# Raw weight loads ahead of step 0, shifted q/k and v projections, two interleaved units, a last unit in token halves

**Profiler page.** How to read it: one execution, slowest core, us unless ns; L and a number is a source line. 1 busy time by engine, 2 the same in 40 slices (tenths; PEclk the granted TensorE clock), 3 DMA queues, 4 the chain that set the end, 5 groups by cost and what they waited for, 6 DMA issues and landing times.

```text
span 1403.7 us, 21130 instructions
## 1 busy us (share of the span) xinstructions
PE 1329.7 (95%) x7352; PEld 1031.1 (73%) x7352; DVE 674.4 (48%) x1358; ACT 608.1 (43%) x1770; POOL 400.7 (29%) x459
## 2 busy tenths in 40 slices
PE   5687889999999999999999999999999999999997
PEld 3444667767767767767767767788888888888886
DVE  4467764665664664664665763511223133233222
ACT  2455654553554554454455551523333333333321
POOL 1454475443343343353352241400001011011000
PEclk7789999999999999999999999999999999999999
DMA  6564379678578578488479647672122121121100
GB/s 189 137 194 122 102 252 314 233 221 253 185 228 262 166 244 262 158 243 268 152 228 299 231 143 263 237 250 90 38 68 62 44 68 46 60 68 38 53 31 15
DMA packets 90138, 228.82 MB, mean 163 GB/s; under 512 B 11312, under 2 KB 20144, under 8 KB 89904
## 3 DMA queue, kind: packets, MB, share of 16 engines
q1 hardware_dynamic: 90032, 227.47, 51.7%
HBM read 156.12 MB, written 62.91 MB: 156 GB/s over the span
## 4 chain that ended last, share of the span: by engine, by line
PE 84%; POOL 4%; DVE 3%; ACT 3%; DMA 2%; issue 2%; SPq 2%; DVEq 0%; ACTq 0%; POOLq 0%
PE bank L679 35%; PE bank L760 25%; PE bank L738 6%; PE bank L605 4%; PE bank L591 3%; PE bank L618 3%; PE bank L517 2%; PE bank L537 2%; PE bank L526 1%; ACT prob L802 1%; DMA qk_d<-rope_q 1%; PE bank L686 1%; POOL rope_q L1198 1%; POOL ring_lo L1215 1%; POOL rope_p L1190 1%
## 5 line engine op out<-in xcount | busy, mean ns | idle before, releaser
L679 PE MATMUL bank<-h_hi,ring_hi 128*128 128x512 f32 x512 | 207.5, 405 | 11.4 <-POOL h_lo L1209 9.1
L1242 POOL TENSOR_TENSOR prob<-prob,inv 128x512 f32<-128x512 f32 x128 | 133.0, 1041 | 262.4 <-DVE inv L985 262.4
L679 PE MATMUL bank<-h_lo,ring_hi 128*128 128x512 f32 x512 | 200.7, 392 | 0.0
L679 PE MATMUL bank<-h_hi,ring_lo 128*128 128x512 f32 x512 | 200.3, 391 | 0.0
L760 PE MATMUL bank<-h_hi,wh_hi 128*128 128x512 f32 x512 | 200.0, 391 | 0.0
L760 PE MATMUL bank<-h_lo,wh_hi 128*128 128x512 f32 x512 | 199.9, 390 | 0.0
L760 PE MATMUL bank<-h_hi,wh_lo 128*128 128x512 f32 x512 | 199.2, 389 | 0.0
L802 ACT ACTIVATE prob<-merged_s,low 128x128 f32<-128x128 f32 x512 | 198.6, 399 | 0.2 <-DVE low L965 0.2
L1169 DVE TENSOR_TENSOR h_lo<-h_s,h_hi 128x512 fp32r<-128x512 f32 x64 | 44.3, 692 | 313.8 <-ACT h_hi L928 313.8
L975 DVE COPY_PREDICATED probT<-lower_s,bank 128x512 f32<-128x512 uint8 x128 | 93.8, 733 | 184.9 <-PE bank L605 184.9
L792 ACT ACTIVATE merged_s<-bank 128x256 f32<-128x256 f32 x192 | 63.0, 380 | 274.3 <-PE bank L591 274.1
(11 more groups left out here) (115 smaller groups left out, 2533.0 us busy)
## 6 DMA issues: line engine op xcount, KB each, us to landing
ring_hi<-w_hi_d SPq DMA_DIRECT2D x84, 512.0 KB, 4.5
ring_lo<-w_lo_d SPq DMA_DIRECT2D x84, 512.0 KB, 5.9
qk_s<-qk_d SPq DMA_DIRECT2D x128, 192.0 KB, 6.0
h_d<-h_s SPq DMA_DIRECT2D x64, 256.0 KB, 5.2
h_in<-h_d SPq DMA_DIRECT2D x64, 256.0 KB, 2.8
qk_d<-qk_hi SPq DMA_DIRECT2D x16, 512.0 KB, 6.3
qk_d<-qk_hi SPq DMA_DIRECT2D x32, 256.0 KB, 6.6
qk_d<-rope_q SPq DMA_DIRECT2D x32, 256.0 KB, 4.2
```

The lines of the kernel that those rows point to most:

```text
L679: mm = pe.matmul(acc[:, :], w, a, start=(first and n == 0), stop=(last and n == 2))
L1242: pool.tensor_tensor(p[:], p[:], inv[T % 2][:].unsqueeze(2).broadcast_to([P, GH, P]), ALU.mult).then_inc(prob_ready, 1)
```

**Timings so far.**

| | before |
|---|---|
| median of 3 runs | 1406.62 us (1405.85 to 1408.24) |
| the profiled execution, its own time | 1405.49 us |
| its span | 1403.7 us |
| PE busy | 1329.7 us (95%) |
| DVE, ACT, POOL busy | 674.4, 608.1, 400.7 us |

**Reference program.**

```python
def attention(x, Wqkv, Wout):          # x: 8 x 512 x 256
    q, k, v = split(x @ Wqkv, 3)       # 16 heads of 16
    q, k = rope(q), rope(k)
    s = q @ k.T / sqrt(16)             # keys at most 127 behind the query
    return softmax(masked(s)) @ v @ Wout

def ffn(x):
    h = silu(x @ w1.T * w1_s) * (x @ w2.T * w2_s)
    h = gelu(h @ h1.T * h1_s)          # exact gelu
    h = gelu(h @ h2.T * h2_s)
    return h @ w3.T * w3_s

x = layernorm(x + attention(x, Wqkv, Wout))
x = layernorm(x + ffn(x))
```

**Change tried.**

- The raw loads of the first three ring slots are issued before step 0; their splits are at steps 4, 7 and 10 (before: 3, 6 and 9) and their stores at 5, 8 and 11 (before: 4, 7 and 10).
- The q/k projections go from steps 5, 7, 12, 13 (of 16) to 7, 8, 13, 14, the second v projection from 8 to 5, the split of x from 15 to 16, and the loads of q/k with them. The high part of q/k is stored with two transfers in place of three, with the same bytes.
- The first two h1 units are interleaved: pieces 0 to 2 of unit 0, pieces 0 to 2 of unit 1, piece 3 of unit 0, piece 3 of unit 1. The load of ring slot 7 and the copy of the first unit come one step later.
- The scaling and splitting of w3 and the loads of h1 come later, and the low half of the first h1 split moves from behind the steps into them.
- The last h2 unit of the last sequence runs in two halves of 256 tokens, in banks 1 and 2, with w3 between and behind them.

```diff
@@ -37,15 +37,16 @@
 
-QK_A = (5 - 16, 12 - 16)
-QK_B = (7 - 16, 13 - 16)
-V_STEP = (3 - 16, 8 - 16)
+QK_A = (7 - 16, 13 - 16)
+QK_B = (8 - 16, 14 - 16)
+V_STEP = (3 - 16, 5 - 16)
 HEAD_STEP = (7, 11, 15, 19)
...
 LOAD_X = 10
-SPLIT_X = 15 - 32
-QK_LOAD = (12 - 16, 13 - 16, 2, 4)
+SPLIT_X = 16 - 32
+QK_LOAD = (13 - 16, 13 - 16, 3, 4)
+QK_STORES = 4 * 16
 
@@ -62,15 +63,20 @@
 HIGH_STEP = {1: (0,), 2: (1,), 3: (2, 3), 4: (4, 5), 5: (6,), 6: (7,)}
-H1_STEP = (7, 8, 10, 11, 12, 14, 15, 16)
+H1_STEP = (8, 8, 10, 11, 12, 14, 15, 16)
+H_FIRST = ((0, 0), (0, 1), (0, 2), (1, 0), (1, 1), (1, 2), (0, 3), (1, 3))
 SLOTS = 12
...
 SLOT_COLS = 4 * 2 * P
+SLOT_STEP = (-2, -1, 0, 2, 3, 4, 6, 8, 8, 10, 11, 12)
+RAW_STEP = (3, 6, 9) + tuple(FFN_AT + (4 * j - 6) // 3 for j in range(NRING, SLOTS))
 STEP_END = FFN_AT + 16 * NB + 1
...
 W3_STEP = 16 * NB + 6
-H1_LOAD = 16 * NB + 9
+W3_SPLIT = 16 * NB + 22
+H1_LOAD = 16 * NB + 13
 FIRST_ROPE = (1, 2)
+HALVES = (slice(0, TB // 2), slice(TB // 2, TB))
 WO_STEP = 6
@@ -303,10 +309,6 @@
 
-        def raw_step(j):
-
-            return 2 + 3 * j - FFN_AT if j < NRING else (4 * j - 6) // 3
-
@@ -329,9 +331,10 @@
                         sp.wait_ge(qk_in[g % NQK], 64 * (g // NQK + 1))
-                sp.dma_start(rows_d[hf][:, 0], qk_hi[:].bitcast(F32)).then_inc(qk_out, 16)
-                sp.dma_start(rows_d[hf][0:64, 1], qk_hi[0:64].bitcast(F32)).then_inc(qk_out, 16)
-                sp.dma_start(rows_d[hf][64:128, 2], qk_hi[64:128].bitcast(F32)).then_inc(qk_out, 16)
+                for rows, parts in ((slice(0, 64), slice(0, 2)), (slice(64, 128), slice(0, 3, 2))):
+                    sp.dma_start(rows_d[hf][rows, parts],
+                                 qk_hi[rows].bitcast(F32).unsqueeze(1).broadcast_to([64, 2, 2, TB])
+                                 ).then_inc(qk_out, 16)
 
@@ -342,7 +345,7 @@
                 g, hf = 4 * b + hg, hg // 2
-                sp.wait_ge(qk_out, 80 * (2 * b + hf + 1))
+                sp.wait_ge(qk_out, QK_STORES * (2 * b + hf + 1))
                 wait_count(sp, score_done, 8 * (g - 2))
@@ -416,6 +419,8 @@
             load_qk(0, 1)
+            for j in range(NRING):
+                load_weights(0, j)
 
@@ -423,7 +428,7 @@
                 if m == 3:
-                    sp.wait_ge(qk_out, 80 * 2 * NB)
+                    sp.wait_ge(qk_out, QK_STORES * 2 * NB)
                 if m == 4:
@@ -432,12 +437,12 @@
                 for j in range(SLOTS):
-                    b = ffn_block(T, (4 * j - 6) // 3)
+                    b = ffn_block(T, SLOT_STEP[j])
                     if b is not None and b > 0:
                         load_weights(b, j)
-                    if T == FFN_AT + raw_step(j):
+                    if j >= NRING and T == RAW_STEP[j]:
                         load_weights(0, j)
-                    if T == FFN_AT + raw_step(j) + 2:
+                    if T == RAW_STEP[j] + 2:
                         store_weights(j)
@@ -653,12 +658,14 @@
 
-                idx = q if q < GLU_UNITS else GLU_UNITS + (q - GLU_UNITS) // 4
-                j = q // 4
-                part = 0 if q < GLU_UNITS else q % 4
+                if q < GLU_UNITS:
+                    idx, part, j = q, 0, q // 4
+                else:
+                    h, part = H_FIRST[q - GLU_UNITS] if q < GLU_UNITS + 8 else divmod(q - GLU_UNITS, 4)
+                    idx, j = GLU_UNITS + h, GLU_UNITS // 4 + h
                 if q == 0:
                     pe.wait_ge(bx_ready, KD * (b + 1))
-                if q % 4 == 0:
+                if (q % 4 if q < GLU_UNITS else part) == 0:
                     ring_ready(b, j)
@@ -728,8 +735,11 @@
 
+                halved = b == NB - 1 and m == KH - 1
                 pe.wait_ge(h2_split, KH * b + m + 1)
                 for t in range(NT):
+                    if halved and t == 2:
+                        pe.wait_ge(h2_split, KH * NB + 1)
                     if m == 0 and t % 2 == 0:
@@ -742,6 +752,16 @@
 
+            def second(b, m, acc, tok):
+
+                for k in range(KH):
+                    if m == 0:
+                        pe.wait_ge(h1_split, KH * b + k + 1)
+                    for n, (w, a) in enumerate(passes(wh2_hi[m][:, k * P:(k + 1) * P], wh2_lo[m][:, k * P:(k + 1) * P],
+                                                      h1_hi[b % 2][:, k, tok], h1_lo[b % 2][:, k, tok])):
+                        mm = pe.matmul(acc[:, tok], w, a, start=(k == 0 and n == 0), stop=(k == KH - 1 and n == 2))
+                mm.then_inc(h2_mm, 1)
+
@@ -751,22 +771,19 @@
                         pe.wait_ge(h2_ready, KH * b + m - 1)
-                    for k in range(KH):
-                        if m == 0:
-                            pe.wait_ge(h1_split, KH * b + k + 1)
-                        for n, (w, a) in enumerate(passes(wh2_hi[m][:, k * P:(k + 1) * P],
-                                                          wh2_lo[m][:, k * P:(k + 1) * P],
-                                                          h1_hi[b % 2][:, k, :], h1_lo[b % 2][:, k, :])):
-                            mm = pe.matmul(ps_ffn[m % 2][:, :], w, a, start=(k == 0 and n == 0),
-                                           stop=(k == KH - 1 and n == 2))
-                    mm.then_inc(h2_mm, 1)
+                    if b == NB - 1 and m == KH - 1:
+                        second(b, m, ps_ffn[1], HALVES[0])
+                        third(b, m - 1)
+                        second(b, m, ps_ffn[2], HALVES[1])
+                        third(b, m)
+                        continue
+                    second(b, m, ps_ffn[m % 2], slice(0, TB))
                     if b == 0 and m == 1:
...
                         third(b - 1, KH - 1)
-            third(NB - 1, KH - 1)
 
@@ -781,7 +798,7 @@
                 act.wait_ge(rope_sum, n + 1)
-                wait_count(act, qk_out, 80 * n)
+                wait_count(act, qk_out, QK_STORES * n)
                 act.activation(qk_hi[:], rope_p[:], ACT.Copy).then_inc(qk_high, 1)
@@ -899,7 +916,7 @@
                 for j in range(SLOTS):
-                    if T == FFN_AT + raw_step(j) + 1:
+                    if T == RAW_STEP[j] + 1:
                         weight_top(j)
@@ -911,14 +928,14 @@
                     act.activation(wh2_hi[m][:], wh2_raw[m][:], ACT.Copy).then_inc(wc_hi, 1)
-                if T == W3_STEP + 2:
+                if T == W3_SPLIT:
                     act.wait_ge(w3_scaled, 1)
...
             for b in range(NB):
-                for m in range(KH):
+                for m in range(KH if b < NB - 1 else KH - 1):
                     act.wait_ge(h2_mm, KH * b + m + 1)
@@ -928,6 +945,14 @@
                         split_h1(b + 1, m)
+            act.wait_ge(h2_split, KH * NB - 2)
+            act.wait_ge(w3_done, KH * NB - 2)
+            for half in range(2):
+                act.wait_ge(h2_mm, KH * NB + half)
+                act.activation(h2_s[1][:, HALVES[half]], ps_ffn[1 + half][:, HALVES[half]], ACT.Gelu,
+                               scale=sh2_s[:, KH - 1:KH]).then_inc(h2_ready, 1)
+                act.wait_ge(h2_ready, KH * NB + half)
+                act.activation(h2_hi[1][:, HALVES[half]], h2_s[1][:, HALVES[half]], ACT.Copy).then_inc(h2_hi_ready, 1)
 
@@ -936,7 +961,7 @@
                 wait_count(dve, qk_low, n)
-                wait_count(dve, qk_out, 80 * n)
+                wait_count(dve, qk_out, QK_STORES * n)
                 dve.tensor_tensor(rope_p[:, 0, :], src[:, :], cos_s[:], ALU.mult)
@@ -1044,6 +1069,12 @@
+
+            def split_h1(b, k):
+
+                dve.wait_ge(h1_hi_ready, KH * b + k + 1)
+                dve.tensor_tensor(h1_lo[b % 2][:, k, :], h1_in[k % 4][:], h1_hi[b % 2][:, k, :].bitcast(F32),
+                                  ALU.subtract).then_inc(h1_split, 1)
 
@@ -1140,15 +1171,11 @@
                                       ALU.subtract).then_inc(wc_split, 1)
-                if T == W3_STEP + 2:
+                if H1_LOAD + 1 <= T < H1_LOAD + 1 + KH:
+                    split_h1(0, T - H1_LOAD - 1)
+                if T == W3_SPLIT:
                     dve.wait_ge(wc_hi, KH + 1)
...
-
-            def split_h1(b, k):
-
-                dve.wait_ge(h1_hi_ready, KH * b + k + 1)
-                dve.tensor_tensor(h1_lo[b % 2][:, k, :], h1_in[k % 4][:], h1_hi[b % 2][:, k, :].bitcast(F32),
-                                  ALU.subtract).then_inc(h1_split, 1)
 
@@ -1161,10 +1188,8 @@
 
-            for k in range(KH):
-                split_h1(0, k)
             for b in range(NB):
-                for m in range(KH):
+                for m in range(KH if b < NB - 1 else KH - 1):
                     dve.wait_ge(h2_hi_ready, KH * b + m + 1)
@@ -1175,6 +1200,10 @@
                         normed(y_s, cmeanvar, m - 1, b - 1, crstd_ready, y_ready)
+            for half in range(2):
+                dve.wait_ge(h2_hi_ready, KH * NB + half)
+                dve.tensor_tensor(h2_lo[1][:, HALVES[half]], h2_s[1][:, HALVES[half]],
```

(5 more changed lines are left out.)

**Forecast.** TensorE was taken as the bound, carrying 1329.7 of the 1403.7 us span, with only idle time to win. The terms 10 + 9 - 1 + 2 + 0.5, about 20 us, gave 1386 us, range 1376 to 1399.

**Outcome.** The kernel now needs 1.6% less time.

The kernel after takes 1384.48 us (median, 1382.8 to 1385.8) against 1407.43 us before in the same comparison: ratio 0.9836, 95% interval 0.9819 to 0.9853. The profiled execution has a span of 1384.0 us against 1403.7 us, 19.7 us less; it is the slowest of the four of the kernel after.

| mark | before, us | after, us | gained up to here |
|---|---|---|---|
| first scores | 29.22 | 31.02 | -1.8 |
| first feed-forward matmul | 151.3 | 139.8 | 11.5 |
| first h2 matmul (end of the steps) | 951.8 | 932.2 | 19.6 |
| end | 1403.7 | 1384.0 | 19.7 |

The account below looks back on a forecast made before the run.

Parts of the forecast that it names:

- 10 us in the start: Until 150 us: raw loads requested first and the first weight store one step later win 10 us.
- 8 us in the steady blocks: Steady blocks: 9 us won from the wait for the last h0 split, 1 us taken back for the silu wait.
- 2 us at the end of attention: End of attention: the split of w3 on ScalarE and VectorE delays one gate, 2 us to win.
- 0.5 us in the tail: Tail: token halves hide the last gelu and split behind matmuls for the first two token tiles, 0.5 us; the rest stays serial.
- the stall from about 59 to 71 us: Start: raw block requested at 59.45 us behind q/k transfers, landing after 7.73 us, then a 2.35 us GpSimd split; should mostly close.
- only its idle time can be won back: Whole kernel: TensorE carries 1329.7 of 1403.7 us and its arithmetic is unchanged, so only idle time can be gained.
- move by one step but stay: 0 us: Start, later steps: the GpSimd collisions shift by one step but remain, gaining 0 us.
- the wait for the last h0 split: Steady blocks: the first h1 unit waits 1.3 us per block behind the q/k rotation on GpSimd; removing it gives 9 us.
- a longer silu wait: Steady blocks: the first q/k half moved onto the gate phase feeds the silu wait, 0.75 us per block before; costs 1 us.
- the interleave and the later rotation both remove it: Steady blocks: both the interleave and the later q/k rotation remove the 1.3 us wait per block, 9 us over 7 blocks.
- The way in which it might have been slower: Steady blocks: ring slot 4 held three pieces longer, 4 us more wait in each of eight blocks, 1412 us; chance of slower 0.07.

**Why the prediction was right, and where its terms were wrong.**

The prediction said 1386 us, from four terms: 10 us in the start, 8 us in the steady blocks, 2 us at the end of attention, 0.5 us in the tail. Measured were 1384.48 us, against 1407.43 us for the kernel before (ratio 0.9836, interval 0.9819 to 0.9853), and in the traces 11.5, 8.1 (with the end of attention) and 0.1 us.

**The main cause is the order of the sync queue's list in the start, and the prediction had that.** Put into the kernel before by itself, the early request of the first three weight blocks with the split and store one step later made it 1387.09 us, ratio 0.9858: 20.1 us, where the whole change gave 22.9 us. The prediction counted 10 us for this part: the stall from about 59 to 71 us, a raw load requested behind the q/k transfers, with 7.73 us to landing and a GpSimd split behind it. That stall closed. Steps 6 to 8 took 18.6 us before and take 7.6 us with this part alone.

The one-step shift of split and store alone, with the request still in the loop, gave 13.1 us (1393.07 us, ratio 0.9909). Before, the store of the first weight block held the sync queue until 46.57 us, and the second q/k store stood behind it and was issued at 47.43 us; with the shift it was issued at 41.81 us. Split and store moved together in this run, so that the store is what counted is read from the traces and was not tried by itself. Requesting early on top gave 7.0 us more, by the difference of the two savings: with the shift alone the request goes out at 53.88 us, lands after 9.65 us, and step 10 starts 7.6 us late. The wait for the weight store is the wait of a list, not of a transfer. The Trainium skill says in "DMA: Bandwidth & Descriptors", section "Anatomy of one DMA — SWDGE (gpsimd) path": a semaphore wait happens on the issuing sequencer before dispatch, and the DMA engines themselves do not wait. That section is about transfers issued by GpSimd. The trace agrees for these, which the sync engine issues: everything behind that wait was issued at 46.57 us and later.

**The premise that failed is "only its idle time can be won back".** From the first scores to the first feed-forward matmul the kernel before takes 122.1 us, with TensorE busy for 93.1 us and idle for 29.0 us at a mean granted clock of 0.81. With the early request and the shift alone it takes 103.7 us, busy for 86.6 us and idle for 17.1 us at 0.87, with the same 496 matmul records. So 11.9 us of the gain are idle time, close to the 10 us that were counted, and 6.5 us are the same matmuls in less time. The trace before shows why. Behind waits of 4.9, 3.9 and 2.5 us the clock was granted at 0.50, the lower of its two levels (1.2 GHz), for more than 4 us each time: from 58.77, 69.74 and 85.61 us. Four transposes took 1.11 us there and 0.66 us at 1.00. A wait priced by its length alone was priced too low: the one of 2.5 us cost 4.5 us. The kernel after with the raw loads put back into the loop shows the same from the other side: it is idle for 28.4 us of this stretch, almost as long as the kernel before, but busy for only 86.9 us, and the stretch takes 115.3 us. No kernel was run at a fixed clock; the split of 11.9 and 6.5 us is read from two traces.

**The later collisions on GpSimd, counted as "move by one step but stay: 0 us", did move and stay.** Before, the split of q/k and the third weight split both fall into step 9. With the shift alone they are in steps 9 and 10, and steps 11 to 12 take 3.2 us in place of 7.8 us. The full change moves the q/k split to step 10 as well, and they collide again: splits at 71.34 and 73.73 us, a wait of 2.7 us. What that costs the full change is open. Its steps 12 to 13 take 6.2 us, but from step 11 to step 14 it needs 13.7 us, against 13.0 us with the shift alone, 13.9 us with the early request too, and 17.8 us before; the work in these steps differs a little by the moved projections.

**A cost the prediction left out: the merged store of q/k.** With the three old transfers put back into the kernel after, it took 1380.19 us (ratio 0.9815): 4.3 us less by the medians, 3.0 us by what each saved against the kernel before measured with it. The intervals of the two ratios overlap, but none of its five executions was as slow as the fastest of the kernel after. The two transfers with a repeated source move the same bytes but slow the issue of the next two by 2.1 us, and the first scores wait for that chain: they start at 31.0 to 31.7 us in the four traces with the merged store and at 29.0 to 29.5 us in the four without.

**That the start came out at 11.5 us, near the 10 us counted, is in part luck.** The early request and the shift alone shortened it by 18.6 us. In the full change the merged store took some 2 us back at the first scores. The profiled execution of the kernel after also had the lower clock once more, at the very end of the start: it reached the first feed-forward matmul at 139.8 us and a kernel with the same program up to there at 136.9 us. The rest of the 7.1 us is not separated. So two errors of opposite sign met in this term.

**Steady blocks: net right, by other parts than stated.** Predicted: the wait for the last h0 split goes, 9 us, less 1 us for a longer silu wait. The wait went from 9.1 us to nothing and the silu wait stayed at 6.2 us over the whole trace. The prediction said that the interleave and the later rotation both remove it. Without the interleave the kernel took 1391.41 us, with waits of 0.7 in place of 1.4 us per block: the rotation halves it. With the old projection steps and the interleave none is left, at 1382.52 us. So the interleave does the work, 6.9 us by the medians. The moved projections brought no measurable gain and came with one wait of 3.3 us for the normalised rows, until 767.97 us. That wait is 3.0 to 3.3 us in the three traces with both moved projections and early loads, 1.7 us in the one with moved projections and the loads in the loop, and absent with the old steps; in the trace ScalarE had just waited 7.1 us for a block of h2 weights. What makes it was not tried. Taken together: 9.1 + 1.5 (the gate behind the split of w3, for which 2 us were predicted) - 3.3 = 7.3 of the 8.1 us.

**Tail: a hidden piece was brought into the open.** Predicted 0.5 us, got 0.1 us. Before, the second-last w3 piece ran while ScalarE and VectorE worked on the last unit; its first output row add came 8.66 us after the last unit's first matmul (1385.21 to 1393.87 us). Now that piece (1.44 us) stands between the two halves, so TensorE needs 2.88 + 1.44 + 2.89 = 7.2 us before the last gelu can begin, against 5.48 us. The halves make gelu, copy and split shorter (about 1.3 against 2.0 us), but the first row add also stands behind the second half's split on VectorE and starts 8.54 us after the mark. This is read from the traces; the tail was not tried apart.

**The way in which it might have been slower did not come.** The ring slot held three pieces longer caused no wait: between 260 and 838 us TensorE waited for no weight block. The 1412 us given for it do not follow from its own numbers either: eight blocks with 4 us more are 32 us, and on top of 1386 us that is 1418 us.

**What to carry to other kernels.**

Where one queue's list carries both stores that wait for computation and loads that others need, read what each wait in the list holds up behind it: moving the split and store of the first weight blocks one step back was worth 13 us here, and requesting the loads early 7 us on top. Where TensorE is lightly loaded, look at the granted clock behind each wait and price the slower matmuls with it; with the early request alone they were a third of what the start won. Price each part of a change by itself, also those with equal bytes: the merged store cost time and the moved projections gave nothing inside a change that paid. Before splitting a last unit, see what ran hidden behind its element-wise work; here such a piece came in front of it, and the tail won 0.1 us.

**What the runs showed of the hardware.**

Two 512 KB stores that name a 64-partition source twice are not cheaper to issue than one of 512 KB and two of 256 KB with the same bytes. In the first q/k store the pair took 1.34 us against 1.54 us for the three, but the next two 256 KB stores then took 1.94 and 2.21 us on the sync queue in place of 1.04 and 1.03 us. In the second q/k store the pair took 3.23 us and the three 2.37 us.

TensorE's clock was granted at 0.50 behind waits of 2.5, 3.9 and 4.9 us in the start of the kernel before, and at 1.00 over steps 7 to 11 of the kernel with the early request, where the longest wait was 0.3 us. Four 128x128 transposes took 1.11 us at the one and 0.66 us at the other.

TensorE's 24 matmuls with 256 columns took 2.88 us and 24 with 512 columns 5.48 us, both at a granted clock of 1.00. A unit in two halves therefore took 5.77 us of TensorE, 0.3 us or 5% more than in one.
